# Two chunks of x go ahead of W_lang, and the orders of the similarity stage are written anew

## The chip, the cores and the metric

The kernel runs as one program on the 8 cores of one Trainium2 chip (cores 0 to 3 are one die, 4 to 7 the other). Nothing passes between the cores. Each computes the whole 512 x 512 adjacency again and then its own 8 of the 64 batches. The time is the device time of the slowest core, in microseconds (us). Three runs of the kernel before took 287.6, 287.95 and 288.01 us; the median is 287.95.

## The reference

Shapes: x is 64 x 128 x 512 (batch, row, node), the four weights W_lang, W_grav, W_V and W_O are 512 x 512. Cut to what this change touches, the first layer builds one graph for the whole batch:

```python
xn = transpose(x, (2, 0, 1))                       # 512 nodes, 64 batches, 128 rows
x_norm = xn / maximum(norm(xn, axis=-1), 1e-12)    # each (node, batch) is a vector of 128
mean_sim = einsum('nbl,mbl->nm', x_norm, x_norm) / 64
mask = top_k(mean_sim, 153) without the node itself
A = where(mask, mean_sim, 0); An = dinv[:, None] * A * dinv[None, :]
x = layernorm(x + (An applied to xn @ adj + bias))
```

The second layer is an attention-like layer over the 128 rows of each batch. It uses W_lang only in the product of z_l with itself, so the kernel needs W_lang only as the 512 x 512 product ml = W_lang^T W_lang. A last layernorm follows.

## The kernel before, in words

The program has three stages: `similarity` (mean_sim and, beside it, ml), `graph_and_weights` (the top-k search and the products of weights), and `layers`. The change lies in `similarity` alone.

**Tiles.** The 64 batches are 32 pairs. They are loaded in 10 chunks of 2, 2, 4, 4, 4, 8, 8, 8, 8 and 16 batches (`CHUNKS`), by DMAs of two batches (512 KB) each, into a ring for 32 batches. A chunk is normed as a whole, its pairs are then multiplied one by one.

**What a chunk needs (names as in the order tables).** ScalarE squares its pieces (`square`, line 410: 128x1024 for two batches, 128x2048 for four). VectorE folds the squares: `add` puts a second piece onto the first (514, 128x2048), `two` folds four rows to two (519, 128x1024), `one` folds two to one (526, 128x512). TensorE sums over the 128 rows with small products (`reduce`, 634); for the chunks in `SUMMED_BY_TENSOR` it takes the two rows as they are, with twice the products, and no `one` is needed. ScalarE takes the root (417), VectorE the reciprocal (`invert`, 534 and 536), ScalarE spreads it (`widen`, 425) and TensorE turns it (`expand`, 642).

**What a pair needs.** VectorE `scale` (545), ScalarE `hi` (434: the rounded copy), VectorE `lo` (551: the rest), and TensorE `gram` (656, 660, 663: 16 plus 2 products into banks that add up over all pairs). `hi` and `lo` are called once a pair in fixed order; four pairs are in flight.

**What W_lang needs.** Four loads of 256 KB, four `wl` on ScalarE (438), four `wlow` on VectorE (556), then `ml` 0 to 3 on TensorE (613, 12 products each). Its banks are copied out by `mlhi` (444) and `mllo` (562, 564). The first `gram` uses the same banks and waits for all four `mllo`; line 648 marks the place just before it.

**Beside it.** `gates` on VectorE (568 to 585) is seven small instructions that prepare the mask and the gate factors; ScalarE's `vh`, `oh`, `gh` round the other weights, and GpSimd's `vl`, `ol`, `gl` (488 to 501) take the rest of each.

**What sets the order.** Each engine runs its instructions in the order in which they are written. Tables name, for each pair, the steps that an engine does before that pair's own step: `TENSOR_BEFORE`, `SCALAR_BEFORE`, `VECTOR_BEFORE`. So `SCALAR_BEFORE[1]` is what ScalarE does between `hi` of pair 0 and `hi` of pair 1. SyncE's queue issues all loads in program order and stands still at a wait. Two rules bind it here. The split copies of W_lang lie in the ring's rows 16 to 23, so the first load of chunk 5 waits until all of `ml` is done (line 377, `ml_done`), and everything behind it waits too. From batch 28 on, a load waits for `scale` of an earlier pair. GpSimd builds constants at the start and later splits the other three weights (`POOL_ORDER`).

Of the kernel before, what the change touches and what calls it, by code (L numbers as in the profile page):

```python
# [13 lines left out]
P = 128  # L14
B, L, N = 64, 128, 512
NT = N // P
# [17 lines left out]
LOADS = [(k, at, min(at + LOAD_ROWS, rows)) for k, rows in enumerate(CHUNKS) for at in range(0, rows, LOAD_ROWS)]  # L34
PIECES = [(k, i) for k, rows in enumerate(CHUNKS) for i in range(max(rows // PIECE, 1))]
AHEAD = 28
SQ_SLOTS, PAIR_SLOTS = 5, 4
TAIL_PAIRS = 2

TENSOR_BEFORE = {0: "warm20 ml0 ml1 ml2 reduce0 reduce1 ml3 expand0 reduce2 expand1 expand2 reduce3", 1: "reduce4",
                 2: "expand3", 4: "expand4", 5: "reduce5", 6: "expand5", 9: "reduce6", 10: "expand6", 13: "reduce7",
                 14: "expand7", 16: "reduce8", 19: "expand8", 20: "reduce9", 21: "expand9"}
SCALAR_BEFORE = {0: "wl0 wl1 wl2 wl3 square0 square1 root0 square2 root1 widen0 mlhi0 square3",
# [5 lines left out]
VECTOR_BEFORE = {0: "wlow0 wlow1 wlow2 wlow3 invert0 two2 one2 invert1 scale0 mllo0 two3 invert2 one3",  # L52
# [7 lines left out]
SUMMED_BY_TENSOR = (0, 1)  # L60
POOL_ORDER = ("vl0 vl1 vl2 ol0 ol1 ol2 ol3 vl3 gl0 gl1 gl2 gl3")

# [244 lines left out]
def similarity(nc, block, sem, c, banks, shared, x, adj, bias, w_lang, w_grav, w_v, w_o_t, gate, log_sigma, x_own):  # L307
# [9 lines left out]
    l_in = [sem(f"l_in{t}") for t in range(NT)]  # L317
# [40 lines left out]
    @block.sync  # L358
    def _(sp):
        def load(n):  # L360
            k, a, b = LOADS[n]
            first = FIRST_ROW[k]
            rows = x[first:first + CHUNKS[k]].rearrange("b (p j) n -> (b p) j n", j=CHUNKS[k])
            at = first % RING_ROWS
            sp.dma_start(x_ring[:, at + a:at + b, :], rows[:, a:b, :]).then_inc(x_in[piece_number(k, a // PIECE)], 16)

        for t in range(NT):
            sp.dma_start(c["raw_l"][:, t, :], w_lang.rearrange("(t p) d -> p t d", p=P)[:, t, :]).then_inc(l_in[t], 16)
        for n, (k, a, b) in enumerate(LOADS):
            last = FIRST_ROW[k] + b  # L370
            ahead = AHEAD if k < len(CHUNKS) - 1 else RING_ROWS
            if last > ahead:

                sp.wait_ge(scaled, (last - ahead) // 2)
            elif last > RING_ROWS // 2:

                sp.wait_ge(ml_done, NT)
            load(n)
        sp.dma_start(c["adj"][:], adj).then_inc(small_in, 16)
        sp.dma_start(c["bias"][:], bias.rearrange("(p a) -> p a", a=1)).then_inc(small_in, 16)  # L380
        for name, source in (("gate", gate), ("log_sigma", log_sigma)):
            sp.dma_start(c[name][:], source.to_broadcast([P, 1])).then_inc(small_in, 16)
        sp.dma_start(c["raw_v"][:], w_v.rearrange("(t p) d -> p t d", p=P)).then_inc(v_in, 16)
        sp.dma_start(c["raw_o"][:], w_o_t.rearrange("(t p) d -> p t d", p=P)).then_inc(o_in, 16)
        for b in range(GROUP):
            sp.dma_start(c["x_sb"][:, b, :], x_own[b]).then_inc(shared["xb_in"][b], 16)

        sp.wait_ge(reduced, len(CHUNKS))
        sp.dma_start(c["raw_g"][:], w_grav.rearrange("(t p) d -> p t d", p=P)).then_inc(g_in, 16)

        sp.wait_ge(scaled, PAIRS_ALL - 2)
        for b in range(GROUP):
            sp.dma_start(c["x_next"][:, b, :], x_own[GROUP + b]).then_inc(shared["next_in"], 16)

    @block.scalar
    def _(act):
# [77 lines left out]
        for u in range(PAIRS_ALL):  # L474
            for name, at in steps_before(SCALAR_BEFORE, u):
                work[name](*at)
# [1379 lines left out]
```

## Time and profile before

| what | value |
|---|---|
| median of three runs | 287.95 us |
| the profiled execution's own time | 287.79 us |
| its span on the slowest core (core 5), first to last instruction | 285.8 us |
| spans of the eight cores | 282.4 to 285.8 us |
| busy on core 5: TensorE, VectorE, ScalarE, GpSimd | 268.9, 220.0, 161.0, 52.3 us |
| end of the last gram product on core 5 | 145.08 us |

The similarity stage is the first half of the span. "Busy" counts an engine's instructions, waits and clock level not: a product of 128x512 elements takes twice as long when TensorE's granted clock is 0.50 (1.2 GHz) as when it is 1.00 (2.4 GHz). All times of the rows below count from the first instruction of the span. An instruction's duration reaches some tens of ns into the next one of the same engine, so what it costs in a full queue is read from start to start.

### The profile page before, as it was taken

How to read it: one execution, taken by the hardware profiler on the slowest of the kernel's cores; microseconds unless marked ns; L12 is line 12 of the kernel's file. 1: busy time of each engine (PE TensorE's matmuls, PEld its weight loads, DVE VectorE, ACT ScalarE, POOL GpSimd, SP SyncE). 2: the span in 40 equal slices, each digit the busy share in tenths (PEclk: the TensorE clock that was granted, in tenths of full speed). 3: DMA queues.
4: the chain of work that ended last, by engine and by line, in shares of the span. 5: the costliest groups of instructions: out<-in, count | busy, mean ns of one | idle time of the engine just before them, and what ended most of it. 6: DMA issues, size and time to landing. Idle time of an engine off the chain costs nothing.

```text
span 285.8 us, 4103 instructions; the slowest of 8 cores (282.4 to 285.8 us)
## 1 busy us (share of the span) xinstructions
PE 268.9 (94%) x1496; PEld 228.9 (80%) x1496; DVE 220.0 (77%) x379; ACT 161.0 (56%) x263; POOL 52.3 (18%) x66
## 2 busy tenths in 40 slices
PE   8994899999999989999999999998999999999991
PEld 2893788988889778888878998786888987987870
DVE  2136979999999999999379759378987174697984
ACT  4365887576648636862159944006446233746764
POOL 5000000000000001999001236700000020121310
PEclk9975589999999999999999999999999999999998
DMA  7996984279557504022000000014000000000033
GB/s 148 300 285 201 215 322 143 82 183 311 169 156 250 193 0 149 0 80 69 0 1 3 0 3 2 0 30 117 3 0 2 0 0 0 3 0 0 19 131 147
DMA packets 10246, 26.56 MB, mean 93 GB/s; under 512 B 1392, under 2 KB 1520, under 8 KB 10224
## 3 DMA queue, kind: packets, MB, share of 16 engines
q1 hardware_dynamic: 10224, 26.29, 30.5%
q8 instruction: 12, 0.20, 0.3%
q14 instruction: 10, 0.08, 0.1%
HBM read 24.18 MB, written 2.10 MB: 92 GB/s over the span
## 4 chain that ended last, share of the span: by engine, by line
PE 56%; DVE 27%; issue 10%; ACT 5%; DVEq 0%; ACTq 0%
PE bank L656 10%; PE bank L1280 8%; PE bank L1278 8%; PE bank L1279 8%; DVE xn L545 6%; PE bank L663 5%; DVE xn_lo L551 4%; DVE sq L514 4%; PE bank L613 3%; PE bank L634 3%; PE bank L599 3%; DVE sq L519 2%; ACT signs L876 2%; DVE stats L1605 2%; PE bank L660 1%
## 5 line engine op out<-in xcount | busy, mean ns | idle before, releaser
L656 PE MATMUL bank<-xn_lo,xn_hi 128*128 128x512 f32 x256 | 96.0, 406 | 1.7 <-DVE xn_lo L551 1.7
L663 PE MATMUL bank<-xn_hi 128*128 128x256 f32 x256 | 72.4, 283 | 0.0
L656 PEld LDWEIGHTS bank<-xn_lo,xn_hi 128*128 128x128 f32 x256 | 49.0, 191 | 10.2 <-DVE xn_lo L551 2.1
L663 PEld LDWEIGHTS bank<-xn_hi 128*128 128x128 f32 x256 | 49.1, 192 | 2.8
L434 ACT ACTIVATE xn_hi<-xn 128x1024 fp32r<-128x1024 f32 x32 | 33.7, 1057 | 28.5 <-DVE xn L545 22.8
L545 DVE TENSOR_TENSOR xn<-x_ring,bank 128x1024 f32<-128x1024 f32 x32 | 38.2, 1213 | 4.5 <-PE bank L642 4.5
L551 DVE TENSOR_TENSOR xn_lo<-xn,xn_hi 128x1024 fp32r<-128x1024 f32 x32 | 40.4, 1271 | 0.0
L410 ACT ACTIVATE sq<-x_ring 128x2048 f32<-128x2048 f32 (+1 forms) x17 | 30.6, 1807 | 2.0 <-DMA x_ring<-in_x 1.9
L490 POOL TENSOR_TENSOR v_lo<-raw_v,v_hi 128x512 fp32r<-128x512 f32 x4 | 7.6, 1930 | 107.9 <-ACT v_hi L451 107.9
L660 PE MATMUL bank<-xn_hi 128*128 128x256 f32 x64 | 18.2, 284 | 0.0
L634 PEld LDWEIGHTS bank<-rows,sq 128*128 128x128 f32 x96 | 13.5, 218 | 3.7 <-issue 3.4
L514 DVE TENSOR_TENSOR sq<-sq 128x2048 f32<-128x2048 f32 x7 | 16.0, 2285 | 0.0
L634 PE MATMUL bank<-rows,sq 128*128 128x2 f32 (+3 forms) x96 | 13.3, 268 | 2.6 <-DVE xn L545 2.6
L1630 DVE TENSOR_TENSOR t_lo<-bank,t_hi 128x512 fp32r<-128x512 f32 x16 | 10.7, 682 | 6.5 <-ACT t_hi L1431 6.5
L1431 ACT ACTIVATE t_hi<-bank 128x512 fp32r<-128x512 f32 x16 | 9.3, 594 | 10.2 <-PE bank L1280 10.1
L1405 ACT ACTIVATE sd<-moments,eps 128x1 f32<-128x1 f32 x16 | 4.7, 296 | 18.0 <-DVE moments L1608 17.7
L1278 PE MATMUL bank<-vo_hi,xw_hi 128*128 128x512 f32 x32 | 12.9, 403 | 0.0
L1280 PE MATMUL bank<-vo_hi,xw_lo 128*128 128x512 f32 x32 | 12.5, 392 | 0.0
L660 PEld LDWEIGHTS bank<-xn_hi 128*128 128x128 f32 x64 | 12.5, 195 | 0.0
L1279 PE MATMUL bank<-vo_lo,xw_hi 128*128 128x512 f32 x32 | 12.5, 390 | 0.0
L519 DVE TENSOR_TENSOR sq<-sq 128x1024 f32<-128x1024 f32 x8 | 9.8, 1219 | 1.4 <-ACT sq L410 1.4
L1579 DVE TENSOR_TENSOR y<-bank,column 128x512 f32<-128x512 f32 x8 | 5.3, 690 | 6.5 <-PE bank L851 6.5
(252 smaller groups left out, 613.2 us busy)
## 6 DMA issues: line engine op xcount, KB each, us to landing
x_ring<-in_x SPq DMA_DIRECT2D x32, 512.0 KB, 7.8
x_sb<-in_x_own SPq DMA_DIRECT2D x8, 256.0 KB, 6.5
out<-raw_o SPq DMA_DIRECT2D x8, 256.0 KB, 2.0
raw_l<-in_L_gnn_W_lang SPq DMA_DIRECT2D x4, 256.0 KB, 3.9
raw_v<-in_L_gnn_W_V SPq DMA_DIRECT2D x1, 1024.0 KB, 9.4
raw_o<-in_L_gnn_W_O SPq DMA_DIRECT2D x1, 1024.0 KB, 11.7
raw_g<-in_L_gnn_W_grav SPq DMA_DIRECT2D x1, 1024.0 KB, 5.5
x_next<-in_x_own SPq DMA_DIRECT2D x4, 256.0 KB, 3.4
```

What stands on the lines that cost most here:

```text
L410: nc.scalar.activation(sq[:, q % SQ_SLOTS, 0:rows, :], x_ring[:, at:at + rows, :], ACT.Square).then_inc(squared, 1)
L434: nc.scalar.activation(xn_hi[:, s, :, :], xn[:, s, :, :], ACT.Copy).then_inc(hi_ready, 1)
L514: nc.vector.tensor_tensor(squares(k), squares(k), squares(k, i), ALU.add).then_inc(added_here, 1)
L545: nc.vector.tensor_tensor(xn[:, u % PAIR_SLOTS, :, :], x_ring[:, at:at + 2, :], norm_bank(k)[:, None, :].to_broadcast([P, 2, N]), ALU.mult ...
L551: nc.vector.tensor_tensor(xn_lo[:, s, :, :], xn[:, s, :, :], xn_hi[:, s, :, :].bitcast(F32), ALU.subtract).then_inc(lo_ready, 1)
L634: last = nc.tensor.matmul(norm_bank(k)[:, t * rows:(t + 1) * rows], squares(k)[:, j, tile_cols(t)], c[f"rows{rows}"][:], start=(j == 0), s ...
L656: nc.tensor.matmul(banks[t][:], left, xn_lo[:, s, j, :], start=first, stop=last_row and t > 0, skip_group_check=True)
L660: nc.tensor.matmul(banks[0][:, a * P:(b + 1) * P], left, xn_hi[:, s, j, a * P:(b + 1) * P], start=False, stop=last_row, skip_group_check=True)
L663: return nc.tensor.matmul(hh(banks, t).rearrange("p (m n) -> p m n", n=P), left, blocks[:, a:b + 1:b - a, :], start=False, stop=last_row, ...
L1278: nc.tensor.matmul(out_ap, lh, rh, start=first, stop=False)
L1279: nc.tensor.matmul(out_ap, lh, rl, start=False, stop=False)
L1280: return nc.tensor.matmul(out_ap, ll, rh, start=False, stop=last)
```

## The change

The two batches of chunk 0 and of chunk 1 are loaded ahead of W_lang's four tiles (`LOADS_BEFORE_W = 2`). `SUMMED_BY_TENSOR` is empty, so chunks 0 and 1 are folded on VectorE (`one0`, `one1`) and their `reduce` has half the products. The three order tables and `POOL_ORDER` are new.

```diff
+LOADS_BEFORE_W = 2
-TENSOR_BEFORE = {0: "warm20 ml0 ml1 ml2 reduce0 reduce1 ml3 expand0 reduce2 expand1 expand2 reduce3", 1: "reduce4",
+TENSOR_BEFORE = {0: "warm20 reduce0 reduce1 expand0 ml0 ml1 ml2 ml3 reduce2 expand1", 1: "expand2 reduce3",
...
-SUMMED_BY_TENSOR = (0, 1)
-POOL_ORDER = ("vl0 vl1 vl2 ol0 ol1 ol2 ol3 vl3 gl0 gl1 gl2 gl3")
+SUMMED_BY_TENSOR = ()
+POOL_ORDER = ("ol0 vl0 ol1 ol2 ol3 vl1 vl2 vl3 gl0 gl1 gl2 gl3")
...
-        for t in range(NT):
-            sp.dma_start(c["raw_l"][:, t, :], w_lang.rearrange("(t p) d -> p t d", p=P)[:, t, :]).then_inc(l_in[t], 16)
         for n, (k, a, b) in enumerate(LOADS):
+            if n == LOADS_BEFORE_W:
+                for t in range(NT):
+                    sp.dma_start(c["raw_l"][:, t, :], w_lang.rearrange("(t p) d -> p t d", p=P)[:, t, :]
+                                 ).then_inc(l_in[t], 16)
```

Lines move down by three in the changed file (line 634 is 637 there, and so on).

SyncE's queue from its start, before: W_lang's four tiles (`raw_l`), eight loads of x, then six behind the wait for `ml`.

```order
L368 DMA raw_l<-in_L_gnn_W_lang 128x512 x4
L365 DMA x_ring<-in_x 128x1024 x8
L365 DMA x_ring<-in_x 128x1024 [waits ml_done] x6
L365 DMA x_ring<-in_x 128x1024 [waits scaled] x18
L379 DMA adj<-in_adj 128x128
```

And with the change:

```order
L366 DMA x_ring<-in_x 128x1024 x2
L371 DMA raw_l<-in_L_gnn_W_lang 128x512 x4
L366 DMA x_ring<-in_x 128x1024 x6
L366 DMA x_ring<-in_x 128x1024 [waits ml_done] x6
L366 DMA x_ring<-in_x 128x1024 [waits scaled] x18
```

The first two loads of x have changed places with W_lang; the six loads behind `ml_done` are the same ones.

TensorE, before, where the last tile of W_lang stands (`l_hi`, `l_lo` are its split copies; `rows_57,sq` is `reduce` of a chunk of two batches). Ahead of these rows stand the 20 warming products and the other rows of `ml0` to `ml2`.

```order
L613 MATMUL bank<-l_hi 128x512
L613 MATMUL bank<-l_lo,l_hi 128x512
L613 MATMUL bank<-l_hi,l_lo 128x512
L634 MATMUL bank<-rows_57,sq 128x2 x16
L613 MATMUL bank<-l_hi 128x128
L613 MATMUL bank<-l_lo,l_hi 128x128
```

And with the change, TensorE from its start (`inv_wide` is `expand`):

```order
L602 MATMUL bank<-zeros_b 128x512 x20
L637 MATMUL bank<-rows_57,sq 128x2 x8
L645 MATMUL bank<-ident,inv_wide 128x128 x4
L616 MATMUL bank<-l_hi 128x128
L616 MATMUL bank<-l_lo,l_hi 128x128
L616 MATMUL bank<-l_hi,l_lo 128x128
```

Both chunks' `reduce` and the first `expand` now stand between the warming products and the first product of W_lang.

ScalarE, before, around `hi` of pair 1 (the first `xn_hi` row here) and the first square of chunk 5 (`x_in5`):

```order
L444 ACTIVATE ml_hi<-bank 128x384 [waits ml_done]
L444 ACTIVATE ml_hi<-bank 128x128
L434 ACTIVATE xn_hi<-xn 128x1024 [waits scaled]
L410 ACTIVATE sq<-x_ring 128x2048 [waits reduced,x_in5]
L434 ACTIVATE xn_hi<-xn 128x1024 [waits scaled]
L417 ACTIVATE root<-bank 128x4x4 [waits inverted,reduced]
L410 ACTIVATE sq<-x_ring 128x2048 [waits reduced,x_in6]
```

And with the change, around the same two:

```order
L447 ACTIVATE ml_hi<-bank 128x384 [waits ml_done]
L447 ACTIVATE ml_hi<-bank 128x128
L420 ACTIVATE root<-bank 128x4x4 [waits inverted,reduced]
L413 ACTIVATE sq<-x_ring 128x2048 [waits l_low,x_in4]
L428 ACTIVATE inv_wide<-inv 128x512 [waits expanded,inverted]
L413 ACTIVATE sq<-x_ring 128x2048 [waits reduced,x_in5]
L437 ACTIVATE xn_hi<-xn 128x1024 [waits scaled]
L413 ACTIVATE sq<-x_ring 128x2048 [waits reduced,x_in6]
```

The square of chunk 5 stood behind `hi` of pair 1; it now stands ahead of it, and the squares of both its pieces stand ahead of `hi` of pair 2.

## Rows read from the trace of the kernel before

**Rows 1.** The page, busy tenths of VectorE in 40 slices of the span

```profile
DVE  2136979999999999999379759378987174697984
```

**Rows 2.** Spans of two cores and their mean granted clock

```profile
core 4: 282.4 us, clock 0.973
core 5: 285.8 us, clock 0.960
```

**Rows 3.** TensorE's timeline (start, us), the marking before the first gram: core 4, core 5

```profile
29.42 0.59 PE L648 MATMUL bank<-self_b,ident_b 128*128 128x128 bf16 x4
...
33.44 0.59 PE L648 MATMUL bank<-self_b,ident_b 128*128 128x128 bf16 x4
```

**Rows 4.** The chain that ended last, core 5, 104 to 112 us: start, us, what

```profile
106.27 1.15 DVE xn_lo L551
...
107.47 0.49 PE bank L656
...
110.75 0.44 PE bank L642 x4
```

**Rows 5.** TensorE's timeline, core 5: ml2, reduces of chunks 0 and 1, ml3, expand0; last gram

```profile
12.28 0.22 PE L613 MATMUL bank<-l_hi 128*128 128x128 f32 x1
...
14.19 3.93 PE L634 MATMUL bank<-rows,sq 128*128 128x2 f32 x32
17.98 0.45 PE L613 MATMUL bank<-l_hi 128*128 128x128 f32 x1
...
21.65 1.05 PE L642 MATMUL bank<-ident,inv_wide 128*128 128x128 f32 x4
...
144.80 0.28 PE L663 MATMUL bank<-xn_hi 128*128 128x256 f32 x1
```

**Rows 6.** ScalarE's timeline, core 5: last tile of W_lang, chunk 1, chunk 5

```profile
9.14 0.63 ACT L438 ACTIVATE l_hi<-raw_l 128x512 fp32r<-128x512 f32 x1 [2.13 <-DMA raw_l<-in_L_gnn_W_lang]
...
12.15 1.06 ACT L410 ACTIVATE sq<-x_ring 128x1024 f32<-128x1024 f32 x1 [0.62 <-DMA x_ring<-in_x]
...
32.59 1.90 ACT L410 ACTIVATE sq<-x_ring 128x2048 f32<-128x2048 f32 x1
```

**Rows 7.** Busy time by stretch, core 5: stretch, its us, engines, granted clock, DMA share

```profile
18.00:20.00 2.00, 2.00 (x9) 2.00 (x10) 1.81 (x2) 1.23 (x5) 0.00 (x0) 0.50 1.00 317
22.00:24.00 2.00, 0.70 (x4) 0.30 (x2) 1.26 (x2) 0.01 (x1) 0.00 (x0) 0.50 0.28 16
...
38.00:40.00 2.00, 2.00 (x17) 1.87 (x16) 2.00 (x2) 1.04 (x3) 0.00 (x0) 1.00 1.02 418
```

**Rows 8.** The two loads of x that follow ml_done, core 5

```profile
L365 SPq DMA_DIRECT2D x_ring<-in_x x2: 328/378/429, 21.9 to 22.3; - x2
...
DMA to landing us min/median/max: 5.6/6.1/6.5
```

**Rows 9.** VectorE's timeline, core 5, around lo of pair 1 (the row at 35.03)

```profile
34.43 0.69 DVE L526 TENSOR_TENSOR sq<-sq 128x512 f32<-128x512 f32 x1
35.03 1.22 DVE L551 TENSOR_TENSOR xn_lo<-xn,xn_hi 128x1024 fp32r<-128x1024 f32 x1
36.17 0.25 DVE L534 RECIPROCAL inv<-root 128x16 f32<-128x16 f32 x1
...
36.53 1.22 DVE L551 TENSOR_TENSOR xn_lo<-xn,xn_hi 128x1024 fp32r<-128x1024 f32 x1
37.67 2.29 DVE L514 TENSOR_TENSOR sq<-sq 128x2048 f32<-128x2048 f32 x1
...
43.33 2.35 DVE L545 TENSOR_TENSOR xn<-x_ring,bank 128x1024 f32<-128x1024 f32 x2 [2.24 <-PE bank L642]
```

**Rows 10.** Timelines, core 5: VectorE's first row of `gates` and the row after; GpSimd then

```profile
129.93 1.32 DVE L572 TENSOR_SCALAR mask<-ident 128x128 f32<-128x128 f32 x1
...
133.12 3.93 DVE L551 TENSOR_TENSOR xn_lo<-xn,xn_hi 128x1024 fp32r<-128x1024 f32 x2
...
128.87 7.10 POOL L500 TENSOR_TENSOR g_lo<-raw_g,g_hi 128x512 fp32r<-128x512 f32 x4
```

More of the change, by code:

```diff
@@ L36 @@
 AHEAD = 28
+LOADS_BEFORE_W = 2
 SQ_SLOTS, PAIR_SLOTS = 5, 4
 TAIL_PAIRS = 2
-TENSOR_BEFORE = {0: "warm20 ml0 ml1 ml2 reduce0 reduce1 ml3 expand0 reduce2 expand1 expand2 reduce3", 1: "reduce4",
-                 2: "expand3", 4: "expand4", 5: "reduce5", 6: "expand5", 9: "reduce6", 10: "expand6", 13: "reduce7",
-                 14: "expand7", 16: "reduce8", 19: "expand8", 20: "reduce9", 21: "expand9"}
-SCALAR_BEFORE = {0: "wl0 wl1 wl2 wl3 square0 square1 root0 square2 root1 widen0 mlhi0 square3",
[5 rows of a table removed]
-VECTOR_BEFORE = {0: "wlow0 wlow1 wlow2 wlow3 invert0 two2 one2 invert1 scale0 mllo0 two3 invert2 one3",
[7 rows of a table removed]
-SUMMED_BY_TENSOR = (0, 1)
-POOL_ORDER = ("vl0 vl1 vl2 ol0 ol1 ol2 ol3 vl3 gl0 gl1 gl2 gl3")
+TENSOR_BEFORE = {0: "warm20 reduce0 reduce1 expand0 ml0 ml1 ml2 ml3 reduce2 expand1", 1: "expand2 reduce3",
+                 2: "reduce4", 3: "expand3", 4: "expand4", 5: "reduce5", 6: "expand5", 8: "reduce6", 11: "expand6",
+                 12: "reduce7", 14: "expand7", 16: "reduce8", 18: "expand8", 21: "reduce9", 22: "expand9"}
+SCALAR_BEFORE = {0: "square0 square1 wl0 root0 wl1 widen0 root1 wl2 wl3 widen1",
[5 rows of a table added]
+VECTOR_BEFORE = {0: "one0 one1 invert0 wlow0 wlow1 wlow2 invert1 scale0 wlow3",
[7 rows of a table added]
+SUMMED_BY_TENSOR = ()
+POOL_ORDER = ("ol0 vl0 ol1 ol2 ol3 vl1 vl2 vl3 gl0 gl1 gl2 gl3")
 AIM = TOPK - 4
```

24 rows, old and new, of tables (SCALAR_BEFORE, VECTOR_BEFORE) are left out of this document.

## The prediction, made blind

> **What bounds the kernel now.** I read the views in this order: the spans of the cores, the chain that ended last, the timelines of TensorE, ScalarE and VectorE at the start, the busy time by stretch, and the loads. The slowest core is core 5 with 285.8 us, the quickest core 4 with 282.4 [rows 2]. The profiled execution took 287.79 us, so 2.0 us lie around its span; the median of the three runs shown, 287.95, is 0.16 above it. The reader should see that the cores differ already at the start: core 4 began its pairs at 29.42 us, core 5 at 33.44 [rows 3]. Of these 4.0 us, 3.4 are still there at the end. So what moves the first pairs on all engines moves the end, nearly one for one.
>
> In the pairs there are two regimes. From slice 5 to slice 17 VectorE is full [rows 1], and up to 107 us the chain goes through it: `lo` of pair 20 starts at 106.27, takes 1.15, and pair 20 starts on TensorE at 107.47 [rows 4]. From there TensorE runs without a gap: twelve pairs and one `expand` of 0.44 end at 144.80 + 0.28 = 145.08 [rows 4, 5]. That is (145.08 - 107.47 - 0.44) / 12 = 3.10 us a pair. So the end is set by the time at which VectorE finishes its last late `lo`, plus the pairs that are left.
>
> **The change, part by part.** I work it as a balance on VectorE, from `lo` of pair 1 on, since it is full from there in both orders.
>
> *What VectorE does from there.* Before, `lo` of pair 1 started at 35.03 [rows 9] and `lo` of pair 20 ended at 107.42: 72.39 us, with one idle time of 2.24 ahead of chunk 3 [rows 9]. In the new table `lo` of pair 21 takes that place: `two9` and `one9`, the last folds, stand ahead of pair 21, not pair 20. Counted in the tables from `lo` of pair 1: before 20 `lo`, 18 `scale`, 5 `two`, 5 `one`, 7 `add` and 6 `invert`; now 21 `lo`, 21 `scale` and the same folds and inverts. That is four instructions more, at 1.14 each (36.53 to 37.67, rows 9): 4.56 us. In return one pair less is left for TensorE, 3.10 us. So the new end is later than the old one by (S - 35.03) + 4.56 - 3.10 = S - 33.57, where S is the time at which `lo` of pair 1 starts. The rest hangs on S: break-even is 33.57 us. I keep the idle time of 2.24 as it is; between nothing and twice that, the sum moves by 2.24 either way.
>
> *What S waits for.* ScalarE now does the square of chunk 5 ahead of `hi` of pair 1 (the order shown above; before, it ran behind it, at 32.59, rows 6, when its data had long landed). That square needs two loads, which SyncE issues only when `ml` is done. Before, `ml` ended at 21.65 [rows 5], the loads were issued at 21.9 and 22.3, and took 5.6 and 6.5 us to land [rows 8]. So the second lands 0.25 + 0.4 + 6.5 = 7.15 us after `ml`. Then come the square, 1.90, and `hi`, 1.06 as other 128x1024 passes [rows 6]. S = end of `ml` + 10.1. This is the new wait; on ScalarE `hi` of pair 1 is queued behind it, and VectorE waits for that with its folds for chunk 4 done. Break-even is an end of `ml` at 23.5 us.
>
> *When `ml` ends.* The first megabyte in the queue is now x of chunks 0 and 1. On core 5 the first megabyte, then W_lang, had landed when ScalarE took it up at 9.14; the next one, x, was there 3.0 us later, at 12.15 [rows 6]. So x may land sooner when it goes first: the bounds are about 6 and 9.14 us, and I take 8.3. Then: square 1.06, `one1` 0.60 (34.43 to 35.03, rows 9). TensorE stands ready, but `ml0` is now behind both `reduce` and `expand0`. The two `reduce` before took 17.98 - 14.19 = 3.79 for twice the products, so one of the new ones is 0.95; `expand0` at most 1.05 [rows 5]. In this time TensorE has little to do, and its granted clock falls in such places: it was 0.50 from 18 us on, still so at 22 to 24 us with TensorE busy 0.70 of 2.0, and back at 1.00 only at 38 us, when pairs had run without a gap [rows 7]. A tile of `ml` took 14.19 - 12.28 = 1.91 us at the full level and 21.65 - 17.98 = 3.67 at half [rows 5]. With `reduce1` and `expand0` at half (1.9 and 1.05) and one tile at half: 8.3 + 1.06 + 0.60 + 1.9 + 1.05 + 3.67 + 3 x 1.91 = 22.3. With all at full and x at 6.0 it is 17.1 or, by the tiles of W_lang behind x, some 19; with all four tiles at half and x at 9.14 it is 28.4. I take 22.3, since it is nearest to the row of a stretch in which the engine restarts slow and then runs full.
>
> S = 22.3 + 10.1 = 32.4, and the end moves by 32.4 - 33.57 = -1.2 us. 287.79 - 1.2 = 286.6 us.
>
> *What costs nothing, and its cover.* `one0` and `one1` (0.6 each) lie in time in which VectorE waits for data. The first pair's products start some 6 us earlier, at half level, and are over by about 32 us: that gain is real on TensorE, but it is not the engine that sets the end there. `gates` moves from pair 30 to pair 23. It stood from 129.93 to 133.12, 3.19 us, while GpSimd worked [rows 10], and was covered by TensorE's backlog. Now only 2 x 3.10 + 0.44 = 6.6 us lie between the starts of pairs 21 and 23, and VectorE has three `lo` and `scale`, an `invert` and `gates` to do in it: 3.4 + 0.5 + 3.2 = 7.1, so 0.5 late, and with the next pair's three passes (3.4 against 3.1) 0.8. But GpSimd's first split now comes behind a ScalarE step that stands behind `hi` of pair 23, so `gates` runs before it. I take nothing; the bounds are 0 and +0.8.
>
> The Trainium skill says on this (SBUF — State Buffer, section Who interferes with whom) that VectorE instructions with two SBUF inputs, or in a two-port mode, and GpSimd instructions that read SBUF shut each other out for a whole instruction. The trace agrees in that a 128x128 pass took 1.32 us beside GpSimd; by the rule `gates` is short here and the 0.8 falls away.
>
> **Rivals.**
>
> *The whole start is gained.* If the earlier start of the pairs went through as between cores 4 and 5 (3.4 of 4.0), some 6 us earlier would give about -5, 282.8 us; with `ml` at the full level throughout (19 us) and the 10.1 behind it, -4.5, 283.3. For it: rows 2 and 3. Against it: between cores all engines were early together, while here VectorE is full and has the same passes to do.
>
> *The new wait takes all of it.* With x at 9.14, as on core 5, `ml` ends at 23.1 and S is 33.2: -0.4, and any 0.2 to 1 us more of landing time makes it nothing. 287.8 us. For it: the slowest of eight cores is the one with the latest load, and core 5's row is such a one.
>
> *TensorE stays at half.* Two more tiles of `ml` at half cost 2 x 1.76 = 3.5 us: `ml` ends at 25.8, S is 35.9, the end +2.3, 290.1 us. It decides from an end of `ml` at 23.5 on. The same happens if the level falls again in the pairs: a pair at half costs 3.1 more, and behind pair 21 nothing covers it. For it: on core 5 the half level held for 20 us, through `ml3` and most of pair 0 [rows 5, 7]. Against it: at 107.47, after a wait of over 1 us behind pair 19, the level held.
>
> The Trainium skill has this as a rule (TensorE: Matmul & The Clock Gate, section HAM oscillation): products that come in bursts, with waits for data between them, are slowed at each restart. By it the first tile of `ml` and the first pair start slow, which the sum has; taken further, to the pairs behind each wait, it gives this rival's 290.1.
>
> **How the numbers follow.** A measurement of this kernel tells 0.2% (0.6 us) from no change, so "no change" is 287.4 to 288.5. Forecast, -0.6 to -2.5 (own range 285.3 to 287.3): 0.45. More than that is gained: 0.08. The new wait takes it, within 0.2%: 0.17. Slower, TensorE at half for longer or in the pairs: 0.30. Faster 0.53, same 0.17, slower 0.30. The range leaves out the whole-start rival and the worse part of the slow one (all four tiles at half, +4.9): 284.8 to 289.9.
>
> **What would show it.** In the changed profile: `ml` ends between 21 and 23.5 us on most cores; the square of chunk 5 waits for its load, with `hi` of pair 1 and VectorE behind it, and VectorE idles 2 to 4 us ahead of that `lo`; S lies near 32.4; pair 0 starts at 25 to 27 us; the chain goes through VectorE up to `lo` of pair 21, which ends near 109.4; `gates` takes 1 to 2 us; the stages behind the last pair keep their length. Wrong would be: `ml` done before 20 us, or the square of chunk 5 without a wait (then more is gained); a granted clock under 1.00 behind pair 2, or `ml` done after 23.5 (then it is slower); TensorE waiting for VectorE behind pair 21.

## The result, and the profile after

The changed kernel takes 292.81 us (median of 4 runs, 291.91 to 295.2) against 287.91 us of the kernel before: a ratio of 1.0178 with a 95% interval of 1.0123 to 1.0233. It is slower by 4.9 us. The forecast was 286.6 us with a range up to 289.9, so both the sign and the range were wrong. In some executions of these kernels the cores of a die run at a lower clock and the time lies above 300 us; such executions are left out of the times below. The profiled execution took 295.2 us with a span of 293.3 us on core 3. It is the longest of the four, so its waits may be larger than those of the median. The spans of the eight cores, 282.4 to 285.8 us before, now reach from 283.9 to 293.3, and which core is slowest changes from run to run.

The page of the changed kernel: the span, and the busy tenths of VectorE and the granted clock of TensorE in 40 slices.

```profile
span 293.3 us, 4073 instructions; the slowest of 8 cores (283.9 to 293.3 us)
...
DVE  1649579997987699999739958638897275687984
...
PEclk9799689999989599999999999999999999999998
```

In [rows 1] VectorE stays at 9 tenths through the pairs. Now it has gaps of 7, 8, 7 and 6 tenths between 66 and 102 us (a slice is 7.3 us). The clock falls beside them, to 8 tenths from 81 us and to 5 from 95 us, which it did not do in the pairs before.

The busy time in two stretches of the pairs, changed kernel, core 3 (stretch, its us, then TensorE, its weight loads, VectorE, ScalarE, GpSimd, the granted clock, the DMA share and GB/s):

```profile
44.00:76.00 32.00, 29.43 (x181) 25.66 (x180) 30.16 (x29) 18.84 (x17) 0.00 (x0) 1.00 0.56 165
76.00:108.00 32.00, 25.92 (x143) 22.93 (x142) 26.14 (x26) 17.80 (x20) 0.00 (x0) 0.84 0.51 166
```

The same stretches before the change, core 5:

```profile
44.00:76.00 32.00, 31.85 (x199) 28.25 (x199) 31.90 (x34) 20.90 (x20) 0.00 (x0) 1.00 0.62 181
76.00:108.00 32.00, 30.15 (x186) 26.20 (x185) 31.93 (x29) 19.00 (x22) 0.00 (x0) 1.00 0.48 152
```

VectorE had 0.2 us of idle time in 64 us. Now it has 7.7. VectorE's timeline says what it waited for. Changed kernel, core 3: `lo` of pairs 1, 10, 11, 15 and 16, and at the end that of pairs 21 and 22 (in brackets the idle time before the instruction, and what ended it).

```profile
31.99 1.23 DVE L554 TENSOR_TENSOR xn_lo<-xn,xn_hi 128x1024 fp32r<-128x1024 f32 x1 [3.10 <-ACT xn_hi L437]
...
69.23 1.23 DVE L554 TENSOR_TENSOR xn_lo<-xn,xn_hi 128x1024 fp32r<-128x1024 f32 x1 [0.75 <-ACT xn_hi L437]
...
72.51 1.23 DVE L554 TENSOR_TENSOR xn_lo<-xn,xn_hi 128x1024 fp32r<-128x1024 f32 x1 [0.92 <-ACT xn_hi L437]
...
86.92 1.23 DVE L554 TENSOR_TENSOR xn_lo<-xn,xn_hi 128x1024 fp32r<-128x1024 f32 x1 [0.76 <-ACT xn_hi L437]
...
97.86 1.23 DVE L554 TENSOR_TENSOR xn_lo<-xn,xn_hi 128x1024 fp32r<-128x1024 f32 x1 [4.52 <-ACT xn_hi L437]
...
116.65 2.36 DVE L554 TENSOR_TENSOR xn_lo<-xn,xn_hi 128x1024 fp32r<-128x1024 f32 x2
```

In five of these rows it waits for `hi` (a sixth such wait, 0.48 us ahead of `lo` of pairs 2 and 3, is not shown). So the question goes to ScalarE. Its timeline, the same core:

```profile
29.10 1.91 ACT L413 ACTIVATE sq<-x_ring 128x2048 f32<-128x2048 f32 x1 [3.61 <-DMA x_ring<-in_x]
30.92 1.04 ACT L437 ACTIVATE xn_hi<-xn 128x1024 fp32r<-128x1024 f32 x1
...
65.81 1.92 ACT L413 ACTIVATE sq<-x_ring 128x2048 f32<-128x2048 f32 x1 [2.06 <-DMA x_ring<-in_x]
...
69.61 1.92 ACT L413 ACTIVATE sq<-x_ring 128x2048 f32<-128x2048 f32 x1 [0.42 <-DMA x_ring<-in_x]
...
87.42 1.28 ACT L469 ACT_TABLE_LOAD   x1
95.07 0.20 ACT L469 ACTIVATE scal<-gate 128x1 f32<-128x1 f32 x1 [6.37 <-DMA log_sigma<-in_L_gnn_log_sigma]
...
96.78 1.99 ACT L437 ACTIVATE xn_hi<-xn 128x1024 fp32r<-128x1024 f32 x2
```

The first pair of rows is the wait that the prediction named: the square of chunk 5 waits for its load, with `hi` of pair 1 behind it. The squares at 65.81 and 69.61 are the same thing again: the second piece of chunk 8, which stood ahead of `hi` of pair 12 before and now stands ahead of pair 10, and the first piece of chunk 9, moved from pair 13 to pair 11. The largest wait is at 95.07: `exps`, the step that takes the exponentials of the gate and of log_sigma, stands 6.37 us for a load of half a kilobyte. `hi` of pair 16 is queued behind it. The new `SCALAR_BEFORE` has `exps` ahead of pair 16; before, it stood ahead of pair 18. The prediction did not look at it.

The load itself, changed kernel, core 3 (its issue, who waited for it, and the time from issue to landing of it and of gate's load):

```profile
L385 SPq DMA_DIRECT2D log_sigma<-in_L_gnn_log_sigma x1: 579/579/579, 85.3 to 85.3; - x1
...
  ACT scal L469: 6.4, 1
...
DMA to landing us min/median/max: 6.5/8.1/9.7
```

SyncE queues adj, bias, gate and log_sigma behind the last load of x, and that load waits for `scale` of an earlier pair. Before the change, on core 5, log_sigma was issued at 82.5 and landed 7.1 us later, at 89.6. ScalarE took it up there at 91.82, without a wait:

```profile
90.53 1.28 ACT L466 ACT_TABLE_LOAD   x1
91.82 0.20 ACT L466 ACTIVATE scal<-gate 128x1 f32<-128x1 f32 x1
```

So the slack was 2.2 us, and the new order moved the step forward by two pairs.

On TensorE (core 3 after the change) one sees the end of `ml`, the restart behind the wait at pair 16, the last gram product, and the half level: the same 128x256 product takes 0.41 us behind the wait and 0.28 at the end.

```profile
20.59 0.40 PE L616 MATMUL bank<-l_hi,l_lo 128*128 128x512 f32 x1
...
99.14 0.79 PE L659 MATMUL bank<-xn_lo,xn_hi 128*128 128x512 f32 x1 [4.12 <-DVE xn_lo L554]
99.73 0.41 PE L663 MATMUL bank<-xn_hi 128*128 128x256 f32 x1
...
152.25 0.28 PE L666 MATMUL bank<-xn_hi 128*128 128x256 f32 x1
```

The last gram product ends at 152.53, against 144.80 + 0.28 = 145.08 in [rows 5]: 7.4 us later, as the profiled execution is (295.2 against 287.79). All of it arises in the pairs.

### The profile page after: what moved, and what is told of

It reads as the page before. It is cut to its first block, busy times and chain, and to the rows that moved or that the text cites. A ratio compares the mean times of both kernels' runs of the same rounds, so it can differ in the third digit from the quotient of the medians.

```text
span 293.3 us, 4073 instructions; the slowest of 8 cores (283.9 to 293.3 us)
## 1 busy us (share of the span) xinstructions
PE 267.3 (91%) x1480; PEld 227.5 (78%) x1480; DVE 222.4 (76%) x381; ACT 159.4 (54%) x263; POOL 53.3 (18%) x66
## 3 DMA queue, kind: packets, MB, share of 16 engines
q1 hardware_dynamic: 10224, 26.29, 29.3%
## 4 chain that ended last, share of the span: by engine, by line
PE 54%; DVE 18%; issue 10%; DMA 9%; ACT 7%; SPq 1%; DVEq 0%; ACTq 0%
PE bank L659 12%; PE bank L1283 8%; PE bank L1281 8%; PE bank L1282 8%; PE bank L666 6%; DVE xn L548 3%; DMA log_sigma<-in_L_gnn_log_sigma 3%; PE bank L616 3%; DVE xn_lo L554 3%; DMA raw_l<-in_L_gnn_W_lang 3%; DMA x_ring<-in_x 3%; ACT signs L879 2%; DVE stats L1608 2%; PE bank L663 2%; DVE sq L522 1%
## 5 line engine op out<-in xcount | busy, mean ns | idle before, releaser
L659 PE MATMUL bank<-xn_lo,xn_hi 128*128 128x512 f32 x256 | 99.9, 419 | 14.1 <-DVE xn_lo L554 12.4
L666 PE MATMUL bank<-xn_hi 128*128 128x256 f32 x256 | 74.0, 289 | 0.0
L659 PEld LDWEIGHTS bank<-xn_lo,xn_hi 128*128 128x128 f32 x256 | 50.8, 198 | 24.2 <-DVE xn_lo L554 13.3
L666 PEld LDWEIGHTS bank<-xn_hi 128*128 128x128 f32 x256 | 50.8, 198 | 3.0
L554 DVE TENSOR_TENSOR xn_lo<-xn,xn_hi 128x1024 fp32r<-128x1024 f32 x32 | 42.0, 1325 | 11.1 <-ACT xn_hi L437 11.1
L498 POOL TENSOR_TENSOR o_lo<-raw_o,o_hi 128x512 fp32r<-128x512 f32 x4 | 8.6, 2180 | 117.1 <-ACT o_hi L459 117.1
L663 PE MATMUL bank<-xn_hi 128*128 128x256 f32 x64 | 18.6, 291 | 0.0
L663 PEld LDWEIGHTS bank<-xn_hi 128*128 128x128 f32 x64 | 12.9, 202 | 0.0
L529 DVE TENSOR_TENSOR sq<-sq 128x512 f32<-128x512 f32 x10 | 6.9, 690 | 7.6 <-ACT sq L413 7.1
L637 PEld LDWEIGHTS bank<-rows,sq 128*128 128x128 f32 x80 | 9.8, 191 | 3.0 <-DVE sq L529 2.3
L637 PE MATMUL bank<-rows,sq 128*128 128x8 f32 (+3 forms) x80 | 9.8, 248 | 1.9 <-DVE sq L529 1.9
```

What stands on the lines that cost most here:

```text
L554: nc.vector.tensor_tensor(xn_lo[:, s, :, :], xn[:, s, :, :], xn_hi[:, s, :, :].bitcast(F32), ALU.subtract).then_inc(lo_ready, 1)
L637: last = nc.tensor.matmul(norm_bank(k)[:, t * rows:(t + 1) * rows], squares(k)[:, j, tile_cols(t)], c[f"rows{rows}"][:], start=(j == 0), s ...
L659: nc.tensor.matmul(banks[t][:], left, xn_lo[:, s, j, :], start=first, stop=last_row and t > 0, skip_group_check=True)
L663: nc.tensor.matmul(banks[0][:, a * P:(b + 1) * P], left, xn_hi[:, s, j, a * P:(b + 1) * P], start=False, stop=last_row, skip_group_check=True)
L666: return nc.tensor.matmul(hh(banks, t).rearrange("p (m n) -> p m n", n=P), left, blocks[:, a:b + 1:b - a, :], start=False, stop=last_row, ...
```

## The experiments

Two theories stood at the start. A: the wait of `exps` is the loss. B: the loss is made at the start, by the squares of chunk 5 ahead of `hi` of pairs 1 and 2. Two more came up on the way. C: TensorE, whose pairs start 10 us earlier (23.9 us against 33.8), waits for VectorE in the pairs, and its level falls at the restarts. D: ScalarE stands at squares whose loads have not landed. "Idle time between `lo` of pairs 8 and 16" below is the sum of the bracketed times of VectorE's rows in that stretch, as 0.75 + 0.92 + 0.76 + 4.52 = 6.95 in the rows above. Over the cores of the changed kernel it was 2.7 to 6.95 us, and none in the kernel before.

### One step or the first squares

`exps` to pair 19:

```diff
-16: "widen7 exps", 18: "root8", 19: "square9.3 widen8"
+16: "widen7", 18: "root8", 19: "exps square9.3 widen8"
```

> The changed kernel with one step moved: `exps` (the exponentials of gate and log_sigma on ScalarE) stands ahead of hi of pair 19 and not of pair 16. Theory A (the loss is the wait of `exps` for the small loads, which SyncE queues behind the last loads of x): ScalarE no longer stands before hi of pair 16, VectorE loses no 1.0 to 4.5 us there, the half level of TensorE between 90 and 104 us is gone on all cores, and the time falls from 292.8 to 286 to 287.5, near the 286.6 forecast. Theory B (the loss is made at the start, by the squares of chunk 5 ahead of hi of pairs 1 and 2, and the wait of `exps` only uses up slack): 291 to 292.8.

Measured: 292.24 us, ratio 1.0151 (1.0123 to 1.0180). A in this form falls. The wait is gone, but ScalarE now spends 3 us on the two table loads ahead of `hi` of pair 19, and VectorE idles 1.4 us there on all cores.

Squares of chunk 5 one pair later in the changed kernel:

```diff
-root2 square4 widen2 square5.0", 2: "square5.1 root3",
+root2 square4 widen2", 2: "square5.0", 3: "square5.1 root3",
```

> The changed kernel with the two squares of chunk 5 one pair later on ScalarE (behind hi of pair 1 and of pair 2, as before the change); `exps` stays ahead of hi of pair 16. Theory A: lo of pair 1 starts 2 to 3 us earlier, but the wait of `exps` is counted from loads that hang on the same pairs, so it stays at 4 to 6 us of ScalarE and the half level behind it too: 290 to 292.5. Theory B: the start was the loss, 287.5 to 288.5.

Measured: 292.77 us, ratio 1.0208 (1.0141 to 1.0274). `lo` of pair 1 starts at 26.8 to 28.9 us instead of 28.3 to 32.4, and nothing of it reaches the end. This does not clear B. The edit also put `root3` behind the second square of chunk 5, where the kernel before has it ahead, and VectorE stood 1.9 to 4.1 us for that root on all cores. Its idle time between `lo` of pairs 1 and 8 was 1.9 to 6.5 us, against 0.3 to 2.9 in the changed kernel.

Both edits together:

> The changed kernel with both moves: `exps` ahead of hi of pair 19, squares of chunk 5 behind hi of pairs 1 and 2. Theory A: 285 to 287, at most 2 us below the run with `exps` alone moved, since the idle 1.6 to 3.6 us of VectorE ahead of lo of pair 1 goes. Theory B: 286 to 288, well below the run with `exps` alone moved.

Measured: 292.93 us, ratio 1.0211 (1.0168 to 1.0253). Neither theory allowed that. Each edit brought a wait of its own: 1.4 us for `exps` at pair 19, as above, and the wait for `root3`, 1.9 to 4.4 us. VectorE of core 1:

```profile
36.19 0.25 DVE L537 RECIPROCAL inv<-root 128x16 f32<-128x16 f32 x1 [4.43 <-ACT root L420]
```

So these two runs cannot price the squares of chunk 5. VectorE also waited for `hi` in pairs 8 to 16 without `exps` standing there, up to 1.7 us in all.

`exps` early in the kernel before, and nothing else:

```diff
-16: "root7 square9.1 widen7", 17: "square9.2", 18: "exps square9.3"
+16: "root7 square9.1 widen7 exps", 17: "square9.2", 18: "square9.3"
```

> The kernel before with one step moved: `exps` stands behind widen7, ahead of hi of pair 16, as in the changed kernel, and all else is as it was. On core 5 of the kernel before ScalarE would come there at 84.1 us and log_sigma landed at 89.65, so it would stand about 4 us, hi of pair 16 and VectorE behind it. Theory A: 291 to 294 (3 to 4 us of VectorE and up to 3 more if TensorE's level falls). Theory B: no cost, 287.5 to 288.5.

Measured: 292.59 us against 287.64, ratio 1.0178 (1.0150 to 1.0205). This one step costs the kernel before as much as the whole change does. ScalarE and VectorE of this kernel, core 5:

```profile
89.67 0.20 ACT L466 ACTIVATE scal<-gate 128x1 f32<-128x1 f32 x1 [4.41 <-DMA log_sigma<-in_L_gnn_log_sigma]
...
92.45 1.23 DVE L551 TENSOR_TENSOR xn_lo<-xn,xn_hi 128x1024 fp32r<-128x1024 f32 x1 [4.19 <-ACT xn_hi L434]
```

A stall of 4.41 us on ScalarE becomes 4.19 on VectorE and 4.9 on the kernel. So the wait of `exps` is enough to make the loss where VectorE has no other idle time, and in the changed kernel it is not alone.

### The wait taken away, and the level kept up

The four small loads ahead of the 19th load of x, `exps` left at pair 16:

```diff
+            if n == 18:
+                sp.dma_start(c["adj"][:], adj).then_inc(small_in, 16)
+                ... (bias, gate, log_sigma)
-        sp.dma_start(c["adj"][:], adj).then_inc(small_in, 16)
-        ... (bias, gate, log_sigma)
```

> The changed kernel with the four small loads (adj, bias, gate, log_sigma) issued by SyncE ahead of the 19th load of x and not behind the last one; `exps` stays ahead of hi of pair 16 and needs no wait there. The run with `exps` moved to pair 19 gained nothing: there ScalarE's two table loads and the exponentials (3 us) stood ahead of hi of pair 19 and VectorE lost 1.4 us, 1.3 of it on TensorE at pair 21, behind which nothing covers. Theory A2 (the wait costs, and the other place costs too): VectorE's idle time between lo of pairs 8 and 16 falls from 2.7 to 6.9 us to 1 to 3.5, none comes at pair 19 or 21, 288 to 290. Theory C (what counts is that TensorE, ready 10 us earlier, waits for VectorE in the pairs wherever that is, and its level falls at a restart): one wait less changes little, 290.5 to 292.5.

Measured: 291.18 us, ratio 1.0115 (1.0062 to 1.0168). That is 1.6 us under the changed kernel, with intervals that overlap. `exps` no longer waits, but on core 1 VectorE still idles 4.2 us in the stretch, now for squares:

```profile
69.76 1.23 DVE L555 TENSOR_TENSOR xn_lo<-xn,xn_hi 128x1024 fp32r<-128x1024 f32 x1 [2.12 <-ACT xn_hi L438]
72.51 1.23 DVE L555 TENSOR_TENSOR xn_lo<-xn,xn_hi 128x1024 fp32r<-128x1024 f32 x1 [0.39 <-ACT xn_hi L438]
87.86 1.23 DVE L555 TENSOR_TENSOR xn_lo<-xn,xn_hi 128x1024 fp32r<-128x1024 f32 x1 [1.69 <-ACT xn_hi L438]
```

The same core's ScalarE, the squares in front of the first and the last of these:

```profile
66.35 1.92 ACT L414 ACTIVATE sq<-x_ring 128x2048 f32<-128x2048 f32 x1 [3.44 <-DMA x_ring<-in_x]
...
84.97 1.92 ACT L414 ACTIVATE sq<-x_ring 128x2048 f32<-128x2048 f32 x1 [1.92 <-DMA x_ring<-in_x]
```

That is theory D in its plainest form. For theory C, 42 products of zeros in the places where TensorE waits:

```diff
-1: "expand2 reduce3",
+1: "expand2 reduce3 fill8",
...
-16: "reduce8",
+16: "reduce8 fill10",
```

> The changed kernel with 42 products of zeros more on TensorE (adding nothing to the sums), put at the six places where it waits: 8 behind reduce3 ahead of pair 1, 6 ahead of pairs 4, 10, 12 and 21, 10 ahead of pair 16; some 0.21 us each at the full level. Theory C (the loss is TensorE's level falling at restarts): no half level behind pair 2 on most cores, which is worth 1.7 us for each 3.4 us of half level, two of them on the slow cores: 288.5 to 291. Theory D (VectorE's idle time by ScalarE's order is the loss): the products only fill waits or cost up to 1.5 us, 292 to 294.

Measured: 292.22 us, ratio 1.0172 (1.0115 to 1.0228), no gain. The level was kept up in the pairs on most cores. The page, VectorE and granted clock:

```profile
DVE  1667659997998999999559949558897175687984
...
PEclk9799689999999999999999999999999999999998
```

From slice 7 on the clock is at 9 tenths or more, and VectorE's gaps are still there. C falls as the main cause. (On two cores one drop was left, at 61 to 65 us.) The added products, 42 at 0.2 us, were put where TensorE waits; what they cost by themselves was not measured.

### The squares of the later chunks

Small loads early, and the squares of chunks 5, 7, 8 and 9 back at their old pairs (as in the diff below, but with `11: "square8.0 root6", 12: "square8.1 widen6"`):

> The run with the small loads early, and also ScalarE's squares of chunks 5, 7, 8 and 9 back at the pairs where they stood before the change (they had been put up to three pairs earlier, ahead of hi of pairs 1, 2, 5, 8, 11, 14 and 15). Theory D (ScalarE stands at squares whose loads have not landed, hi behind it, VectorE idle): VectorE's idle time between lo of pairs 8 and 16 falls under 1.5 us on all cores, lo of pair 21 ends at 106 to 111 us, and the time is 286 to 288.5. Theory C: idle falls, but TensorE still waits at pairs 4, 12 and 21 and its level falls there, 289 to 291.5.

Measured: 291.85 us, ratio 1.0135 (1.0097 to 1.0174). The run tells nothing on D: the edit had put `root6` behind the square of chunk 8, and VectorE waited some 3 us for that root alone. Once more, again with the small loads early, and with `root6` and `widen6` left in their place:

```diff
-root2 square4 widen2 square5.0", 2: "square5.1 root3",
+root2 square4 widen2", 2: "square5.0 root3", 3: "square5.1",
-5: "square7.0", 8: "root5 square7.1 widen5 square8.0",
+6: "square7.0", 8: "root5 square7.1 widen5",
-10: "root6 square8.1 widen6", 11: "square9.0", 14: "root7 square9.1", 15: "square9.2",
-16: "widen7 exps",
+10: "root6 widen6", 11: "square8.0", 12: "square8.1", 13: "square9.0", 14: "root7",
+16: "square9.1 widen7 exps", 17: "square9.2",
```

> The changed kernel with the small loads early and ScalarE's squares of chunks 5, 7, 8 and 9 back at the pairs where they stood before the change, and root6 and widen6 left ahead of hi of pair 10 (in the earlier run root6 had gone behind the square of chunk 8, and VectorE stood some 3 us for it at pair 10 on all cores, so that run did not tell the theories apart). Theory D (ScalarE stands at squares ahead of hi): VectorE's idle time between lo of pairs 8 and 16 is under 1.5 us on all cores, lo of pair 21 ends at 105 to 110 us, 286 to 289. Theory E (VectorE's and TensorE's own tables of the pairs are the loss, not ScalarE's squares): 290 to 292 as with the small loads alone.

Measured: 287.88 us, ratio 0.9987 (0.9963 to 1.0010). VectorE's idle time between `lo` of pairs 8 and 16 is 0.7 us on all cores, `lo` of pair 21 ends at 104.1 to 109.7 us. So the small loads and the squares together are the 4.9 us between the changed kernel and this one. Three more runs split them. Squares of chunks 7 to 9 back (the diff above without its first - and + line, and with the small loads last), nothing else:

> The changed kernel with ScalarE's squares of chunks 7, 8 and 9 back at their old pairs, and nothing else: the squares of chunk 5 stay ahead of hi of pairs 1 and 2, the small loads stay last in SyncE's queue, exps stays ahead of hi of pair 16. If the squares of chunks 7 to 9 alone carry the gain of 3 to 5 us seen with the small loads early: 288.5 to 290. If the wait of exps takes it back: 291 to 293, with 3 us or more of VectorE's idle time ahead of lo of pair 16.

Measured: 292.6 us, ratio 1.0182 (1.0153 to 1.0210), no gain at all. VectorE of core 1 in the stretch:

```profile
78.38 1.23 DVE L554 TENSOR_TENSOR xn_lo<-xn,xn_hi 128x1024 fp32r<-128x1024 f32 x1 [0.39 <-ACT xn_hi L437]
84.90 1.22 DVE L548 TENSOR_TENSOR xn<-x_ring,bank 128x1024 f32<-128x1024 f32 x1 [0.28 <-PE bank L645]
94.24 1.23 DVE L554 TENSOR_TENSOR xn_lo<-xn,xn_hi 128x1024 fp32r<-128x1024 f32 x1 [4.18 <-ACT xn_hi L437]
```

No square's load is waited for there any more, but `exps` still stands for log_sigma, and VectorE 4.18 us behind it. The same edit with the small loads early:

> The same with the small loads early. It differs from the run that came to 287.9 only in the squares of chunk 5 (here ahead of hi of pairs 1 and 2, there behind them). By the balance of the prediction lo of pair 1 is 3 us later here, less the 1 to 3 us that VectorE idles less behind it: 288 to 290. If the squares of chunk 5 are of no account: 287.5 to 288.3.

Measured: 289.09 us, ratio 1.0039 (1.0017 to 1.0061). So the two waits stand one behind the other: taken away singly they are worth 1.6 us and nothing, together 3.7. The squares of chunk 5 are the other 1.2 us (289.09 to 287.88).

### The start alone

The new load order and the new steps ahead of pairs 0 and 1, then the old tables from pair 2 on (`scale2 scale3` stay ahead of `lo` of pair 2):

```diff
-TENSOR_BEFORE = {0: "warm20 ml0 ml1 ml2 reduce0 reduce1 ml3 expand0 reduce2 expand1 expand2 reduce3", 1: "reduce4",
+TENSOR_BEFORE = {0: "warm20 reduce0 reduce1 expand0 ml0 ml1 ml2 ml3 reduce2 expand1", 1: "expand2 reduce3 reduce4",
...
+SCALAR_BEFORE = {0: "square0 square1 wl0 root0 wl1 widen0 root1 wl2 wl3 widen1",
+                 1: "square2 square3 mlhi0 mlhi1 mlhi2 mlhi3 root2 square4 widen2", 2: "square5.0",
...
+VECTOR_BEFORE = {0: "one0 one1 invert0 wlow0 wlow1 wlow2 invert1 scale0 wlow3",
+                 1: "two2 one2 two3 one3 mllo0 mllo1 invert2 mllo2 mllo3 scale1 two4 one4", 2: "scale2 scale3 invert3",
```

> The new load order and the new start (the steps ahead of pairs 0 and 1, chunks 0 and 1 folded on VectorE), then the tables of the kernel before from pair 2 on (squares of chunk 5 behind hi of pairs 1 and 2, exps ahead of hi of pair 18, gates ahead of pair 30, old GpSimd order). Theory D (the loss is in the new orders of the pairs): VectorE is full from lo of pair 3 on as before, lo of pair 20 ends some 4 us earlier than before, the time is 283.5 to 286. Theory C (TensorE's early start makes it wait and fall to the half level in the pairs, whatever their order): 286.5 to 290.

Measured: 284.66 and 285.56 us. With two times only, it was run again:

> The kernel of the run start alone once more, for its time: 284.5 to 285.6 as in its undisturbed runs. VectorE without idle time between lo of pairs 8 and 21, TensorE's granted clock at 1.00 from 45 us on.

Measured: 284.44 us (284.33 to 285.4) against 287.76, ratio 0.9901 (0.9883 to 0.9920). This beats both kernels. Its page and its stretches, core 3:

```profile
span 282.4 us, 4073 instructions; the slowest of 8 cores (279.6 to 282.4 us)
...
PEclk9779779999999999999999999999999999999998
```

```profile
44.00:76.00 32.00, 31.91 (x198) 28.20 (x198) 31.93 (x32) 21.18 (x20) 0.00 (x0) 1.00 0.63 188
76.00:108.00 32.00, 30.04 (x187) 26.21 (x186) 31.90 (x31) 18.30 (x22) 0.00 (x0) 1.00 0.50 164
```

VectorE has 0.2 us of idle time in 64, as before the change, and the clock stays at 1.00. `lo` of pair 1 starts at 26.9 to 29.3 us (35.03 in [rows 9]).

Three edits of this kernel price the parts of the start. W_lang's loads first again:

```diff
-LOADS_BEFORE_W = 2
+LOADS_BEFORE_W = 0
```

> The kernel of the run start alone (new start, old tables from pair 2 on), with W_lang's loads first again. Part tested: the order of the loads. If it carries the gain: x of chunk 0 lands 3 us later and W_lang's split stands behind it on ScalarE, ml ends 3 to 5 us later, all pairs move with it, 287.5 to 290. If the gain comes from the steps' order alone: 284.5 to 286.

Measured: 288.99 us, ratio 1.0048 (1.0031 to 1.0065). The load order is worth 4.5 us: ScalarE gets chunk 0 at 11.23 us on core 5, and `ml` ends at 24.8 to 27.6 us over the cores, where it ended at 18.4 to 23.6. Chunks 0 and 1 summed by TensorE again:

```diff
-SUMMED_BY_TENSOR = ()
+SUMMED_BY_TENSOR = (0, 1)
-VECTOR_BEFORE = {0: "one0 one1 invert0
+VECTOR_BEFORE = {0: "invert0
```

> The kernel of the run start alone with chunks 0 and 1 summed by TensorE as before the change (twice the products in reduce0 and reduce1, no one0 and one1 on VectorE). Part tested: the folds on VectorE. Each reduce takes 1.9 us instead of 0.95 and one fold of 0.6 goes: expected 0 to 1.5 us slower than the run start alone, 284.7 to 287; if the folds were of no account, the same within 0.6 us.

Measured: 284.76 us, ratio 0.9905 (0.9887 to 0.9923), the same. The folds on VectorE are of no account. Squares of chunk 5 ahead of `hi` of pairs 1 and 2, as the change has them:

```diff
-root2 square4 widen2", 2: "square5.0", 3: "root3 square5.1 widen3"
+root2 square4 widen2 square5.0", 2: "square5.1 root3", 3: "widen3"
```

> The kernel of the run start alone (284.4), with the squares of chunk 5 ahead of hi of pairs 1 and 2, as the change has them. By the prediction's term, lo of pair 1 starts 10 us behind the end of ml, at 29 to 32 us instead of 27 to 29, and the end moves by 0 to 2.5 us: 284.5 to 287. If this wait was the loss of the changed kernel: 290 or more.

Measured: 288.4 us, ratio 1.0015 (0.9997 to 1.0033). That is 4.0 us more, beyond the 2.5 that were expected. (`root3` stands behind the second square here, as in the change.) ScalarE and VectorE of core 1, its slowest:

```profile
30.44 1.91 ACT L414 ACTIVATE sq<-x_ring 128x2048 f32<-128x2048 f32 x1 [4.66 <-DMA x_ring<-in_x]
32.25 1.04 ACT L438 ACTIVATE xn_hi<-xn 128x1024 fp32r<-128x1024 f32 x1
...
33.32 1.22 DVE L555 TENSOR_TENSOR xn_lo<-xn,xn_hi 128x1024 fp32r<-128x1024 f32 x1 [4.60 <-ACT xn_hi L438]
```

`lo` of pair 1 starts at 28.5 to 33.3 us, where it started at 26.9 to 29.3, and `lo` of pair 21 ends at up to 110.2 us instead of 105.5. VectorE is full from there on, so the delay stays.

| kernel | small loads early | squares 7 to 9 back | squares of 5 back | old tables from pair 2 | us |
|---|---|---|---|---|---|
| changed | | | | | 292.8 |
| | | | yes, and `root3` later | | 292.8 |
| | | yes | | | 292.6 |
| | yes | | | | 291.2 |
| | yes | yes | | | 289.1 |
| | yes | yes | yes | | 287.9 |
| start, squares of 5 early | | yes | | yes but for them | 288.4 |
| start alone | | yes | yes | yes | 284.4 |

Between 287.9 and 284.4 lie the new tables of VectorE and TensorE from pair 2 on, `exps` and `gates` in their new places, the other steps of ScalarE's table, the place of the small loads, and GpSimd's order. Those 3.4 us were not split. In the kernel of 287.9 the slowest core, core 5, has 5.9 us of VectorE idle time between `lo` of pairs 1 and 8, where the cores of the kernel of 284.4 have at most 2.8. That may be part of them. So may TensorE's level: on that core it fell to 0.50 from 111 to 114 us, behind a wait of 1.28 us for `lo` of pair 21, and from the end of that `lo` to the last product it took 36.0 us where eleven pairs and an `expand` come to 34.5. In the kernel of 284.4 every core stayed at 1.00 from 45 to 140 us.

## Why the prediction was wrong, step by step

*What bounds the kernel.* Right, and it holds in every run, but for falls of TensorE's level behind the crossing (below): VectorE up to a crossing `lo` (the last one that TensorE waits for), then TensorE. `lo` of pair 21 ends at 117.88 on core 3 (the first of the two passes from 116.65), and eleven pairs and an `expand` later, 11 x 3.10 + 0.44 = 34.5 us, the last product should end at 152.4; it ended at 152.53. The stages behind kept their length (293.3 - 152.5 = 140.8; before 285.8 - 145.1 = 140.7).

*The end of `ml` and S.* The wait at the square of chunk 5 came as described. The sizes came near, in part by luck: on core 3 `ml` ended at 20.99 for 22.3, and the 10.1 us behind it were 11.0, so the two misses nearly cancel in S, 31.99 for 32.4. Over the cores `ml` ended between 18.0 and 22.7, on three of them before 20 us, which the prediction had named as a sign of being wrong towards more gain; S was 28.3 to 32.4. (The bound of 17.1 us for `ml` comes to 16.8 by its own terms, 6.0 + 1.06 + 0.60 + 0.95 + 0.53 + 4 x 1.91; the forecast does not rest on it.)

*The passes on VectorE.* Right in number: from `lo` of pair 1 to `lo` of pair 21 the trace has 21 `lo`, 21 `scale`, 7 `add`, 5 `two`, 5 `one` and 6 `invert`, as counted.

*The idle time of VectorE. This is the step that failed.* The balance took VectorE to be "full from there in both orders", and "I keep the idle time of 2.24 as it is; between nothing and twice that". Behind `lo` of pair 1 on core 3 it was 0.95 + 0.48 + 1.10 up to `lo` of pair 8, 6.95 up to pair 16 and 0.47 behind it, together 9.95. Over the cores it was 3.0 to 9.95, and 7.6 or more on six of them. The table of the change said where to look: `exps` went from pair 18 to pair 16, `square8.1` from pair 12 to pair 10, `square9.0` from 13 to 11 and `square9.2` from 17 to 15, each ahead of a `hi` and each behind a load. The prediction asked that question for one square, the first, and not down the whole column of ScalarE. The slack of 2.2 us ahead of `exps` stood in the trace of before.

The sum, for the end of `lo` of pair 21 on core 3: 109.4 forecast, -0.4 for S, +7.7 of idle time (9.95 - 2.24), +1.2 in the passes (75.9 us where 74.7 were reckoned; not followed up): 117.9.

*`gates`.* Right: 1.2 us, from 120.75 to 121.96 on core 3, ahead of GpSimd's work, and covered.

*The folds.* Right at nothing, as the run without them shows.

*The rivals.* "TensorE stays at half" had 0.30 and the right sign, but not the mechanism. The level did fall in the pairs, behind 44 us on every core, and not before the change. The Trainium skill (TensorE: Matmul & The Clock Gate, section HAM oscillation) tells of a kernel whose products came in bursts with waits for loads between them, each burst starting slow. The trace agrees behind the wait of 4.12 us (products at 0.41 us instead of 0.28), and not behind one of 1.25 us on core 5, where the level held. The rival's price was too high: from start to start a 128x512 and a 128x256 product together took 0.64 us at half and 0.35 at full (1.8 times, not twice), so a pair at half costs some 2.5 us more, not 3.1. With zero products in the waits the level stayed up on most cores and the time was 292.2, so the drops follow the loss more than they make it. They do cost where nothing covers them, behind the crossing, as the rival said: in the run with `exps` at pair 19, core 0 fell to half there (108 to 111 us) and took 36.2 us from the end of `lo` of pair 21 to its last product, core 2 without a drop 34.4. Such a tail of about 36 us stands on one core of the changed kernel, not its slowest, on five of that run and on four of the kernel of 287.9; in the kernel before and in the kernels with its tables from pair 2 on no core has one. "The whole start is gained" (282.8) had 0.08. With the waits out of the pairs the start gave 3.3 us of it.

*The sign of the change.* The new start is worth 3.3 us without the wait at the squares of chunk 5. With that wait, as the change has it, nothing of this is left (288.4 us against 287.69), where the forecast counted a gain of 1.2; those two runs have the old tables of VectorE, so they test the start and not the whole balance. The rest is a ScalarE order whose other waits had no term.

## What to carry to other kernels

When a table of steps is rewritten, list every instruction of the in-order engine that moved ahead of a step on the critical chain, and for each that waits for a load read its slack from the trace: when its data landed, when it was taken up. A tiny load at the end of a queue counts as much as a large one. The Trainium skill (DMA: Bandwidth & Descriptors, section Rules for kernel authors) says to issue a load early and wait for it late; this change made one load's wait earlier and left its issue last, and the run with the small loads early had no wait there.

Waits in a row on one engine hide each other. Undoing one may show no gain, or one within the noise (292.6 us for the squares of chunks 7 to 9, 291.2 for the small loads), where undoing all shows 4.9 us, so an experiment that finds nothing does not yet clear its suspect. Putting the step into the kernel that has no such waits prices it at once: 4.9 us for `exps`, 4.0 us for the squares of chunk 5. And look at what else an edit moves: three runs here put a root behind a square, and VectorE waited for the root instead.

## What the runs showed of the hardware

A load of 0.5 KB (log_sigma) took 7.1 us from issue to landing before and 9.7 after, behind 512 KB loads of the same queue. Short waits of TensorE did not all cost its level: on core 5 of the changed kernel it waited 1.25 us at 40.7 and went on at 1.00, and 1.32 us at 105.8 and was at half from 107.4 to 110.8.
